# Routing flags, expert weights and norm shifts formed on GpSimd

**Profiler page.** The page is one execution under the profiler, slowest core; times in us unless marked ns, Lnnn a source line. Parts: engine busy times, 40 slices in busy tenths (PEclk is TensorE's granted clock), DMA queues, the critical chain, the costliest instruction groups (busy, mean ns, idle before and its releaser), DMA issues.

```text
span 254.1 us, 4332 instructions
## 1 busy us (share of the span) xinstructions
PE 221.5 (87%) x1105; PEld 116.4 (46%) x1105; DVE 202.3 (80%) x496; ACT 144.5 (57%) x267; POOL 153.8 (61%) x190
## 2 busy tenths in 40 slices
PE   6565799697998999996998989799989799999993
PEld 1332566576877654442443334344334344344431
DVE  3899999999999727879956999865999966677781
ACT  2345686473663285662778464657465566475561
POOL 1749969645756415985654666457656456455662
PEclk9999999999795558999999999999999999999999
DMA  5991000000000035577007765207745507655601
GB/s 190 356 428 61 0 3 1 0 3 1 0 0 1 0 85 141 120 163 168 3 20 155 168 158 124 49 10 166 163 115 120 143 10 169 150 127 120 181 3 41
DMA packets 12015, 24.87 MB, mean 98 GB/s; under 512 B 1084, under 2 KB 2013, under 8 KB 11869
## 3 DMA queue, kind: packets, MB, share of 16 engines
q1 hardware_dynamic: 11996, 24.66, 37.4%
HBM read 23.34 MB, written 1.31 MB: 97 GB/s over the span
## 4 chain that ended last, share of the span: by engine, by line
PE 33%; DVE 23%; issue 14%; DMA 13%; POOL 10%; ACT 3%; SPq 1%; DVEq 1%; POOLq 0%; ACTq 0%
DMA cw_all<-cw_scratch 10%; PE bank L454 9%; PE bank L456 8%; PE bank L455 8%; DVE bank L1264 4%; POOL h_lo L1486 4%; DVE prob_t L1273 3%; DMA x<-x_in 2%; PE bank L556 2%; POOL score L1413 2%; DVE score L1126 2%; DVE score L1111 2%; POOL w_lo L1421 2%; DVE smax L1118 1%; DMA cw_scratch<-cw_t 1%
## 5 line engine op out<-in xcount | busy, mean ns | idle before, releaser
L1486 POOL TENSOR_TENSOR h_lo<-prob_t,h_hi 128x512 f16<-128x512 f32 x67 | 77.6, 1159 | 53.4 <-ACT h_hi L879 48.2
L454 PE MATMUL bank<-xt_hi,w_hi 128*128 128x512 f16 x136 | 53.2, 391 | 10.8 <-DVE prob_t L1273 10.8
L879 ACT ACTIVATE h_hi<-prob_t 128x512 f16<-128x512 f32 x67 | 42.0, 626 | 30.9 <-DVE prob_t L1273 30.7
L1264 DVE SCALAR_TENSOR_TENSOR bank<-bank,fb,score 128x512 f32<-128x512 f32 x63 | 47.5, 753 | 14.5 <-ACT score L871 9.4
L871 ACT ACTIVATE score<-bank,fb 128x512 f32<-128x512 f32 x68 | 46.2, 680 | 20.3 <-PE bank L456 19.7
L455 PE MATMUL bank<-xt_lo,w_hi 128*128 128x512 f16 x136 | 53.1, 390 | 0.0
L456 PE MATMUL bank<-xt_hi,w_lo 128*128 128x512 f16 x136 | 53.1, 390 | 0.0
L1273 DVE TENSOR_TENSOR prob_t<-bank,cw_all 128x512 f32<-128x512 f32 x63 | 43.6, 692 | 8.3 <-DVE bank L1264 3.2
L454 PEld LDWEIGHTS bank<-xt_hi,w_hi 128*128 128x128 f16 (+1 forms) x136 | 13.7, 100 | 32.2 <-DVE prob_t L1273 12.8
L454 PE MATMUL bank<-h_hi,w_hi 128*128 128x512 f16 (+1 forms) x69 | 26.0, 377 | 0.7 <-POOL h_lo L1486 0.6
L455 PE MATMUL bank<-h_lo,w_hi 128*128 128x512 f16 (+1 forms) x69 | 25.9, 376 | 0.0
(11 more groups left out here) (132 smaller groups left out, 340.4 us busy)
## 6 DMA issues: line engine op xcount, KB each, us to landing
cw_all<-cw_scratch SPq DMA_DIRECT2D x30, 512.0 KB, 6.0
w_raw<-w_in SPq DMA_DIRECT2D x3, 960.0 KB, 11.1
x<-x_in SPq DMA_DIRECT2D x4, 256.0 KB, 6.9
fside<-fside_in SPq DMA_DIRECT2D x1, 1024.0 KB, 8.3
cw_all<-cw_scratch SPq DMA_DIRECT2D x2, 384.0 KB, 5.1
y_out<-x SPq DMA_DIRECT2D x3, 256.0 KB, 6.8
att<-att_in SPq DMA_DIRECT2D x1, 512.0 KB, 5.2
w_raw<-w_in SPq DMA_DIRECT2D x3, 128.0 KB, 7.5
```

The lines of the kernel that those rows point to most:

```text
L454: nc.tensor.matmul(out, w_h, m_h, start=start, stop=False)
L879: nc.scalar.activation(h_hi[:, (b + r) % HBUFS, :], h_v[:, (b + r) % 2, :], ACT.Copy).then_inc(h_hi_ready, 1)
L1264: nc.vector.scalar_tensor_tensor(h_u[:, :], h_u[:, :], cols(fb, FB_B3 + j, 1), silu[:, par, :], ALU.add, ALU.mult).then_inc(u_ready, 1)
L1486: nc.gpsimd.tensor_tensor(h_lo[:, at, :], h_v[:, (b + r) % 2, :], h_hi[:, at, :], ALU.subtract)\
```

**Starting point.**

| | before |
|---|---|
| time, median of 3 runs | 260.71 us (257.97 to 261.7) |
| time of the profiled execution | 255.91 us |
| its span | 254.1 us |
| TensorE products busy | 221.5 us, 87% |
| VectorE busy | 202.3 us, 80%, 496 instructions |
| ScalarE busy | 144.5 us, 57%, 267 instructions |
| GpSimd busy | 153.8 us, 61%, 190 instructions |
| mean granted TensorE clock | 0.953 of full speed |
| chain of waits, by engine | PE 33%, DVE 23%, issue 14%, DMA 13%, POOL 10% |

**Reference program.**

```python
x = x + tanh(g_xattn) * xattn(layernorm(x), ctx, mask, bias)       # 16 heads, 32 keys
x = x + tanh(g_ffn) * ffn(layernorm(x))

# ffn: gate, 32 experts of inner width 64 in 8 groups
scores = softmax(xf @ gw + gb)                                     # (T, 32)
scores_g = scores.reshape(T, 8, 4)
group_scores = sum(top_k(scores_g, 2))                             # best two of a group
keep = the 4 groups of highest group_scores
masked = where(keep[:, :, None], scores_g, -inf).reshape(T, 32)
indices = top_k(masked, 4)
cw[t, indices] = scores[t, indices]                                # expert weights, else 0
y = sum over e of cw[:, e] * ((silu(x @ w1e + b1e) * (x @ w3e + b3e)) @ w2e + b2e)
y = y + shared expert
```

**Change tried.**

- VectorE's comparison `keep` (group scores against the same with the best four replaced by -1) is gone. GpSimd forms `keep` as `g_left < 0`.
- GpSimd no longer forms `shut` and `masked_p`; the experts' top four are taken from `kept_p` itself, where experts of other groups are 0, and are replaced by 0 instead of -1.
- VectorE's comparison `chosen` is gone. GpSimd forms the weights as `kept_p - e_left` in place of `chosen * route_p`.
- The last `match_replace` of each top four is waited for by GpSimd alone, and no longer by VectorE too.
- The shift of each norm, `-mean * rstd`, was one VectorE operation; GpSimd now does it as two, the negated mean before the power and the product after it. VectorE waits for `rstd` only in the norms of which it normalises half.

```diff
@@ VectorE
-            def norm_shift(n):
-                dve.wait_ge(rstd_ready, n + 1)
-                nc.vector.scalar_tensor_tensor(some(shift, n), means(n), -1.0, some(rstd, n), ALU.mult, ALU.mult)\
-                    .then_inc(shift_ready, 1)
             def normalise_half(n):
                 src, b = norm_source(n)
+                dve.wait_ge(rstd_ready, n + 1)
@@ all calls of norm_shift(...) are removed
-            TOP_STEPS = 7
+            TOP_STEPS = 5
-            def top4(src, out, width, nt, count):
+            def top4(src, out, width, nt, taken, count):
                 for t in range(nt):
                     ins = nc.vector.max(cols(top8, t, 8), cols(src, t, width))
                 link(ins, count + 1)
-                link(nc.vector.memset(best[:, :, TOPK:8], -1.0), count + 2)
+                link(nc.vector.memset(best[:, :, TOPK:8], taken), count + 2)
                 for t in range(nt):
-                    ins = nc.vector.match_replace(cols(out, t, width), cols(top8, t, 8), cols(src, t, width), -1.0)
-                link(ins, count + 3)
+                    ins = nc.vector.match_replace(cols(out, t, width), cols(top8, t, 8), cols(src, t, width), taken)
+                return ins
@@ route_groups
-                top4(g_score, g_left, 2 * GROUPS, nt, item * TOP_STEPS + 1)
-                nc.vector.tensor_tensor(by_tile(keep), score_of(g_score), score_of(g_left), ALU.not_equal).then_inc(keep_ready, 1)
+                top4(g_score, g_left, 2 * GROUPS, nt, -1.0, item * TOP_STEPS + 1).then_inc(groups_left, 1)
@@ route_experts
-                dve.wait_ge(masked_ready, item + 1)
-                top4(masked_p, e_left, EXPERTS, nt, item * TOP_STEPS + 4)
-                nc.vector.tensor_tensor(expert(chosen), expert(masked_p), expert(e_left), ALU.not_equal).then_inc(chosen_ready, 1)
+                dve.wait_ge(kept_ready, item + 1)
+                top4(kept_p, e_left, EXPERTS, nt, 0.0, item * TOP_STEPS + 3).then_inc(experts_left, 1)
@@ GpSimd, inverse_deviation
                 nc.gpsimd.tensor_tensor(span(var_eps, at, TPB), var, eps[:, :], ALU.add).then_inc(rstd_step, 1)
+                nc.gpsimd.tensor_tensor(span(neg_mean, at, TPB), mean, neg_one[:, :], ALU.mult).then_inc(neg_mean_ready, 1)
                 pool.wait_ge(rstd_step, n + 2)
                 nc.gpsimd.tensor_tensor(span(rstd, at, TPB), span(var_eps, at, TPB), neg_half[:, :], ALU.pow)\
                     .then_inc(rstd_ready, 1)
+                pool.wait_ge(neg_mean_ready, n + 2)
+                pool.wait_ge(rstd_ready, n + 1)
+                nc.gpsimd.tensor_tensor(span(shift, at, TPB), span(neg_mean, at, TPB), span(rstd, at, TPB), ALU.mult)\
+                    .then_inc(shift_ready, 1)
@@ GpSimd, route_masked becomes route_kept
-                pool.wait_ge(keep_ready, item + 1)
-                nc.gpsimd.tensor_tensor(by_group(kept_p), by_group(route_p), per_head(group(keep), GSIZE), ALU.mult)
-                nc.gpsimd.tensor_scalar(group(shut), group(keep), -1.0, None, ALU.add).then_inc(route_step, 1)
+                pool.wait_ge(groups_left, item + 1)
+                nc.gpsimd.tensor_scalar(group.rearrange("p (t g) -> p t g", t=nt), left, 0.0, None, ALU.is_lt)\
+                    .then_inc(route_step, 1)
                 pool.wait_ge(route_step, item * ROUTE_STEPS + 2)
-                nc.gpsimd.tensor_tensor(by_group(masked_p), by_group(kept_p), per_head(group(shut), GSIZE), ALU.add)\
-                    .then_inc(masked_ready, 1)
+                nc.gpsimd.tensor_tensor(by_group(kept_p), by_group(route_p), per_head(group, GSIZE), ALU.mult)\
+                    .then_inc(kept_ready, 1)
@@ GpSimd, route_weights
-                pool.wait_ge(chosen_ready, item + 1)
+                pool.wait_ge(experts_left, item + 1)
-                nc.gpsimd.tensor_tensor(expert(cw), expert(chosen), expert(route_p), ALU.mult).then_inc(cw_ready, 1)
+                nc.gpsimd.tensor_tensor(expert(cw), expert(kept_p), expert(e_left), ALU.subtract).then_inc(cw_ready, 1)
```

More of the change, by code:

```diff
@@ L93, in program @@
         eps = sb("eps", [P, TPB], F32)
-        neg_half = sb("neg_half", [P, TPB], F32)
+        neg_half, neg_one = sb("neg_half", [P, TPB], F32), sb("neg_one", [P, TPB], F32)
         wq_hi, wq_lo = sb("wq_hi", [P, DIM], F16), sb("wq_lo", [P, DIM], F16)
@@ L109, in program @@
         rstd = sb("rstd", [P, 5 * TPB], F32)
-        shift = sb("shift", [P, 5 * TPB], F32)
+        shift, neg_mean = sb("shift", [P, 5 * TPB], F32), sb("neg_mean", [P, 5 * TPB], F32)
         xn = sb("xn", [P, SEQ], F32)
@@ L139, in program @@
         top8 = sb("top8", [P, TPB * 8], F32)
-        keep, shut = sb("keep", [P, TG], F32), sb("shut", [P, TG], F32)
+        keep = sb("keep", [P, TG], F32)
         kept_p = sb("kept_p", [P, TE], F32)
-        masked_p = sb("masked_p", [P, TE], F32)
         e_left = sb("e_left", [P, TE], F32)
-        chosen = sb("chosen", [P, TE], F32)
         cw = sb("cw", [P, TE], F32)
@@ L169, in program @@
         w_hi_ready, w_split = sem("w_hi_ready"), sem("w_split")
-        eps_ready = sem("eps_ready")
+        eps_ready, neg_mean_ready = sem("eps_ready"), sem("neg_mean_ready")
         bq_scaled = sem("bq_scaled")
@@ L192, in program @@
             sem("logit_psum"), sem("logit_step"), sem("logit_ready"), sem("exp_ready"))
-        lsum_ready, lrec_ready, route_step, pairs_ready, keep_ready, masked_ready, chosen_ready, top_step, cw_ready = (
-            sem("lsum_ready"), sem("lrec_ready"), sem("route_step"), sem("pairs_ready"), sem("keep_ready"),
-            sem("masked_ready"), sem("chosen_ready"), sem("top_step"), sem("cw_ready"))
+        lsum_ready, lrec_ready, route_step, pairs_ready, groups_left, kept_ready, experts_left, top_step, cw_ready = (
+            sem("lsum_ready"), sem("lrec_ready"), sem("route_step"), sem("pairs_ready"), sem("groups_left"),
+            sem("kept_ready"), sem("experts_left"), sem("top_step"), sem("cw_ready"))
         cwt_psum, cwt_ready, cw_stored, cw_spread, first_cw_spread = (
@@ L1025, in _ @@
             input_stats(1)
-            norm_shift(0)
             normalise_half(0)
@@ L1038, in _ @@
             keys_apart(0)
-            norm_shift(1)
             split_lo(0)
@@ L1169, in top4 @@
                 best = top8[:, 0:nt * 8].rearrange("p (t k) -> p t k", t=nt)
-                link(nc.vector.memset(best[:, :, TOPK:8], -1.0), count + 2)
+                link(nc.vector.memset(best[:, :, TOPK:8], taken), count + 2)
                 for t in range(nt):
-                    ins = nc.vector.match_replace(cols(out, t, width), cols(top8, t, 8), cols(src, t, width), -1.0)
-                link(ins, count + 3)
+                    ins = nc.vector.match_replace(cols(out, t, width), cols(top8, t, 8), cols(src, t, width), taken)
+                return ins
             def route_groups(b, t0, nt, item):
                 score_of = lambda t: t[:, 0:nt * 2 * GROUPS].rearrange("p (t g) -> p t g", t=nt)[:, :, 0:GROUPS]
-                by_tile = lambda t: t[:, 0:nt * GROUPS].rearrange("p (t g) -> p t g", t=nt)
                 dve.wait_ge(pairs_ready, item + 1)
@@ L1182, in route_groups @@
                 link(nc.vector.tensor_reduce(score_of(g_score), by_group, AXX, ALU.max), item * TOP_STEPS + 1)
-                top4(g_score, g_left, 2 * GROUPS, nt, item * TOP_STEPS + 1)
-                nc.vector.tensor_tensor(by_tile(keep), score_of(g_score), score_of(g_left), ALU.not_equal).then_inc(keep_ready, 1)
+                top4(g_score, g_left, 2 * GROUPS, nt, -1.0, item * TOP_STEPS + 1).then_inc(groups_left, 1)
             def route_experts(b, t0, nt, item):
-                expert = lambda t: t[:, 0:nt * EXPERTS]
-                dve.wait_ge(masked_ready, item + 1)
-                top4(masked_p, e_left, EXPERTS, nt, item * TOP_STEPS + 4)
-                nc.vector.tensor_tensor(expert(chosen), expert(masked_p), expert(e_left), ALU.not_equal).then_inc(chosen_ready, 1)
+                dve.wait_ge(kept_ready, item + 1)
+                top4(kept_p, e_left, EXPERTS, nt, 0.0, item * TOP_STEPS + 3).then_inc(experts_left, 1)
             ROUTE = (route_sums, route_groups, route_experts)
@@ L1209, in step @@
                 shift_of = norm_at(c, r, SHIFT)
-                if shift_of is not None and not late_norm(shift_of):
-                    norm_shift(shift_of)
                 shift_scores(Tile(c, r, 0))
@@ L1345, in chunk @@
                         if b == 0 and (q, r) == (2, 1):
-                            norm_shift(LAST_NORM)
                             normalise_half(LAST_NORM)
@@ L1374, in _ @@
             nc.gpsimd.memset(neg_half[:, :], -0.5).then_inc(rstd_step, 1)
+            nc.gpsimd.memset(neg_one[:, :], -1.0).then_inc(neg_mean_ready, 1)
+            pool.wait_ge(neg_mean_ready, 1)
             pool.wait_ge(eps_ready, 1)
@@ L1380, in inverse_deviation @@
                 at = norm_tile(n, 0)
```

(25 more changed lines are left out.)

**Forecast.** VectorE was taken to bound the attention stage and TensorE the expert stage. Gains of 3.2 us (shifts) and 1.8 us (flags), together 5.0 us from 260.7, gave 255.7 us, between 252.0 and 259.8.

**After the run.** New time over old: 0.961, so faster.

The changed kernel takes 249.47 us (median of 10 runs) against 257.99 us (median of 10). The medians lie 8.5 us apart; the ratio, which goes by the runs within 1.5% of each kernel's fastest because longer stretches of a lower TensorE clock lengthen the others, is 0.961, 95% interval 0.957 to 0.965: faster by 3.9%, about 10 us. In the profiled execution TensorE was granted full clock for less of the attention stage than in the one of before (mean of the whole 0.906 against 0.953), so its span of 253.8 us, against 254.1 us, hides a gain made later; the stages have to be compared one by one.

What follows compares the result with a forecast made beforehand.

Steps and rivals of the forecast that it cites:

- the flags' and shifts' means of 0.69 to 0.82 us: VectorE's shifts, keep and chosen flags, 16.3 us of busy time: their means for so few elements are mostly waiting for something.
- the term for the expert stage: Expert stage: 10.7 us of flags leave VectorE, of which 1.8 us is counted as gained.
- the chain of waits passes only some of the flags: Expert stage: the chain passes only some flags, such as the 1.17 us one at 186.65, limiting the gain to 1.8 us.
- TensorE's idle time, 2.9 us in a stretch of 31 us: Expert stage: TensorE's slack of 2.9 us in 31 us, given as a reason to count 1.8 us.
- TensorE to set the pace of the whole expert stage: Expert stage: TensorE, busy 28.1 of 31 us, sets the pace, with VectorE at 24.1 behind it.
- The attention stage was put at 3.2 us for the shifts: Attention stage: six of eight shifts, 4.2 us; some only moves to the wait for the scores, so 3.2 us counted.
- VectorE sets the pace in the attention stage: Attention stage, 50 to 82 us: VectorE sets the pace, busy 31.0 of 32 us, GpSimd 18.8.
- The forecast's way to a slower kernel: GpSimd's shift and negated mean delay its bias addition, up to 1 us per six norms: 262 us; slower by over 2%: 0.05.
- the bound was 1.03 us each: GpSimd's two new 128x4 operations per norm: at most 1.03 us each, the time of the same-shape power.

**Why the prediction was wrong.**

The kernel became faster by about 10 us (ratio 0.961, 0.957 to 0.965) and takes 249.5 us. The forecast was 255.7 us, between 252.0 and 259.8: 5.0 us off a starting time of 260.7 us. Of the 6.2 us by which it missed, 2.7 us lie in that starting time, the median of three runs, for which ten runs gave 258.0 us.

The main cause of the gain: the keep and chosen flags were small VectorE operations with two SBUF inputs, and nine of the twelve that were issued beside the units of the expert stage came just behind the start of a 1.16 us GpSimd operation. VectorE stood still until that one ended: 0.90 and 1.17 us, where comparisons of the same sizes that did not have to wait took 0.16 to 0.23 us. With them gone the three batches that have routing beside them take 112.0 us in place of 119.0 us, both at full clock: 1.2 us less from batch 0 to 1, where one of the four flags waited in full, and 2.9 us less in each of the other two, where all four did. With comparisons of the same sizes put back at the same places behind the same waits, batches 1 to 2 and 2 to 3 took 38.9 and 38.8 us (38.8 us each before the change, 36.0 and 35.9 us with it); with one input from PSUM they took 0.16 to 0.22 us each and the three batches 111.7 us.

Point by point:

- The forecast said of the flags' and shifts' means of 0.69 to 0.82 us that they were mostly waiting. That was right. What they waited for was not looked up, and two rows of the timeline would have told: flag and GpSimd operation end together.
- The step that failed is the term for the expert stage: of 10.7 us of flags (of which 0.5 us in fact lay in the attention stage) it counted 1.8 us as gained, and 7.0 us came out. It held two numbers against a larger gain. The first was that the chain of waits passes only some of the flags. The chain of waits names one path; when it runs over a GpSimd or TensorE operation, that operation may itself be late because of a flag some units earlier. The second was TensorE's idle time, 2.9 us in a stretch of 31 us. That is one stretch; over the 119 us of three batches it is about 11 us, and the change took 7 of them. The term was sized by one stretch and the chain in place of the whole stage.
- The forecast took TensorE to set the pace of the whole expert stage, since VectorE was busy for 24.1 of 31 us there. That is a mean over units with routing and without. In the kernel before, VectorE was busy for 9.2 of 10 us from 180 to 190 us, where the routing items lie, and 7.1 of 10 from 200 to 210 us, where none do. In the first kind it set the pace, and time taken off it there came out of the total.
- The attention stage was put at 3.2 us for the shifts, and that size fits as far as it can be seen. The totals do not show it: with only the shifts moved, the expert stage stayed at 119.0 us and the kernel took 254.6 to 263.2 us, a range that overlaps that of the kernel before. But two profiled kernels with the same new routing, one with the shifts on VectorE and one with them on GpSimd (and with spare comparisons that come only after the start of batch 0), had nearly the same clock up to batch 0 (0.84 and 0.85). With the shifts on GpSimd it began at 97.35 us, with them on VectorE at 100.54 us, 3.2 us apart. It is one profile of each, so it is a sign and not proof. What the shifts waited for was the same as with the flags: three of the eight began 0.06 us behind a GpSimd `score` operation and took 1.22 to 1.23 us.
- That VectorE sets the pace in the attention stage holds with the change too, where the clock is full: in a second profile of the changed kernel it was busy for 26.3 of 27 us and TensorE for 24.9. Where TensorE ran at 1.2 instead of 2.4 GHz for part of the stretch, it was the other way round: in the first profile TensorE was busy for 30.9 of 32 us at a mean clock of 0.68, VectorE for 24.7. That limits what a lighter VectorE gives there. The change is not shown to have lowered the clock: the means of its runs were 0.895 to 0.951, those of the kernel before 0.901 to 0.953.
- The forecast's way to a slower kernel, 262 us by the added GpSimd work, did not come: the two added operations took 0.20 and 0.31 us where the bound was 1.03 us each, and GpSimd's total fell by 1.1 us.

The rows that show who sets the pace in the expert stage, of the kernel before (columns: bounds, length, then busy TensorE, weight loads, VectorE, ScalarE, GpSimd, and the granted clock):

```profile
180.00:190.00 10.00, 8.98 (x39) 3.62 (x38) 9.24 (x28) 5.38 (x10) 6.71 (x12) 1.00 0.66 147
...
200.00:210.00 10.00, 9.73 (x47) 4.52 (x47) 7.06 (x11) 6.49 (x11) 5.72 (x5) 1.00 0.09 28
```

The same columns up to batch 0, of the two kernels with the new routing, the shifts on GpSimd and then on VectorE:

```profile
0.00:97.35 97.35, 85.64 (x450) 57.41 (x450) 76.57 (x227) 54.40 (x115) 63.20 (x86) 0.84 0.24 80
```

```profile
0.00:100.54 100.54, 84.97 (x450) 57.29 (x451) 84.30 (x234) 54.73 (x115) 59.70 (x70) 0.85 0.22 77
```

The attention stage of the changed kernel at full clock, in its second profile:

```profile
50.00:77.00 27.00, 24.89 (x191) 19.59 (x190) 26.27 (x73) 17.79 (x42) 19.92 (x23) 1.00 0.00 1
```

One of the three long shifts of the kernel before, and the GpSimd operation beside it:

```profile
48.26 1.23 DVE L984 SCALAR_TENSOR_TENSOR shift<-moments,rstd 128x4 f32<-128x4 f32 x1
```

```profile
48.20 1.27 POOL L1413 TENSOR_TENSOR score<-score,fside 128x512 f32<-128x512 f32 x1
```

**What to carry to other kernels.**

Where a VectorE operation of a few elements with two SBUF inputs shows a mean several times that of its likes, lay it beside GpSimd's timeline. If both end together, the operation costs the rest of GpSimd's, and here either moving it, or giving it one PSUM input, or issuing it ahead of GpSimd's start took that away. Compare stretches only at the same granted clock, also inside a stage that mostly has full clock. Size such a term by the bounding engine's idle time over all stretches where the operation occurs, and split the stage into units with and without it before asking who sets the pace.

**What the runs showed of the hardware.**

- The same 128x64 comparison with two SBUF inputs took 0.22 us when it started 0.05 us ahead of a 1.16 us GpSimd operation, and 1.17 us when it started 0.07 us behind one. GpSimd's operation took 1.18 us in the first case and 1.16 us in the second.
- The large expert operations of VectorE, with one input in PSUM, kept their 0.75 and 0.69 us whatever GpSimd did (0.73 to 0.76 and 0.69 us over 63 of each in the kernel before).
- A semaphore wait of VectorE for its own last operation moved the next one back by only 0.12 us (from 0.05 us ahead of GpSimd's start to 0.07 us behind it), and that cost nearly a microsecond for each of the larger comparisons: 36.6 us for a batch without the wait, 38.8 us with it.
